# Group 0 from transposed token tiles, its own instruction orders, no warm-up matmuls, and a clip folded into a multiplication

### What is the reference?

```python
xn = (x - mean(x)) / sqrt(var(x) + 1e-5)             # per token, 512 channels
# attention: 16 heads of 32 channels
q, k, v = split(xn @ Wqkv.T + bqkv)
q = elu(q * scale) + 1 ; k = elu(k * scale) + 1 ; v = v * scale
y = q * cumsum(k * v) / clip(sum_head(q * cumsum(k)), 1e-3)
att = y @ Wproj.T + bproj
# ffn: token shift
xr = mu_r * xn + (1 - mu_r) * previous_token(xn)
xk = mu_k * xn + (1 - mu_k) * previous_token(xn)
ffn = sigmoid(xr @ W_r) * (relu(xk @ W_k)**2 @ W_v)
out = x + att + ffn
```

### What does the change do?

Group 0 no longer loads `x_t` into `xn`. Its token tiles are normalised in place, tile by tile; TensorE transposes them (16 transposes of 128x128) into PSUM banks 4 to 7; ScalarE rounds the high part from there, and VectorE makes the low part (`x_low`) and the copy to `xn` (`x_copy`). The products with the shifted token are made in the same banks. The matmuls on zeros are gone. Group 0 has an order of its own on ScalarE, VectorE and GpSimd, and 21 low parts of weights are GpSimd's (13 before), 7 VectorE's (15 before). The loads of `vectors` move from ScalarE's queue to SyncE's. `divide` loses its clip; the last multiplication takes the minimum of the reciprocal and 1/1e-3.

```diff
-WARM_UP = 14
-WARM_KEEP = 4
-W_LO_POOL = [0, 1, 2, 3, 16, 17, 18, 19, 20, 21, 22, 23, 24]
+W_LO_POOL = [0, 1, 2, 3, 4, 5, 8, 9, 10, 11, 12, 13, 14, 15, 16, 17, 19, 21, 23, 25, 27]
+        def x_T(c):
+            return psum[:, FIRST + c]
+        def shift_bank(g, kind, c):
+            return x_T(c) if g == 0 and kind == VEC_MU_K else spare
 # SyncE
             load_tokens(0)
-            load_xt(0, 0)
+            sp.dma_start(vecs[:], vectors).then_inc(vec_loaded, 16)
             load_weights(0)
             load_weights(1)
-            load_xt(0, 1)
 # GpSimd
+            def tile_inverse(t):
+                pool.wait_ge(tile_var, t + 1)
+                pool.tensor_tensor(rstd_col[:, t:t + 1], rstd_col[:, t:t + 1], minus_half[:, 0:1], ALU.pow).then_inc(tile_rstd, 1)
+            for t in range(TILES):
+                tile_inverse(t)
+            for n in range(6):
+                w_low(n)
+            for c in range(CB):
+                xk_low(0, c)
+            w_low(8)
+            w_low(9)
+            times_q(0, 0)
...
+            w_low(16)
+            xr_low(0, 0)
+            xr_low(0, 1)
+            row_rstd(1)
+            xr_low(0, 2)
+            xr_low(0, 3)
+            w_low(17)
+            times_q(0, 2)
+            w_low(19)
+            edge(1)
...
 # ScalarE
+            for n in range(FIRST):
+                w_high(n)
+            for c in range(CB):
+                xs_high(0, c)
...
 # VectorE
+            def tile_normalise(t):
+                dve.wait_ge(tile_rstd, t + 1)
+                dve.tensor_scalar(res[:, t], res[:, t], mean_rstd[:, t:t + 1], mean_rstd[:, TILES + t:TILES + t + 1],
+                                  ALU.subtract, ALU.mult).then_inc(tile_norm, 1)
+            def x_copy(c):
+                dve.wait_ge(xs_hi_done, c + 1)
+                dve.tensor_copy(body(c), x_T(c)).then_inc(xn_done, 1)
+            def x_low(c):
+                hi, lo = s_pair(0)
+                dve.wait_ge(xs_hi_done, c + 1)
+                dve.tensor_tensor(lo[:, c], x_T(c), hi[:, c].bitcast(F32), ALU.subtract).then_inc(xs_lo_done, 1)
 # divide
-                dve.tensor_scalar(den[:], den[:], DENOM_EPS, None, ALU.max).then_inc(clip_done, 1)
-                dve.wait_ge(clip_done, i + 1)
                 dve.reciprocal(rden[:], den[:]).then_inc(rden_done, 1)
...
-                dve.tensor_tensor(kv(e), kv(e), kk(e), ALU.mult).then_inc(y_done, 1)
+                dve.scalar_tensor_tensor(kv(e), kk(e), 1.0 / DENOM_EPS, kv(e), ALU.min, ALU.mult).then_inc(y_done, 1)
 # TensorE
-            pe.wait_ge(zeros_ready, 1)
-            for _ in range(WARM_UP):
-                pe.matmul(psum[:, FIRST], ka_hi[:, 0, 0:P], ka_hi[:, 0], start=True, stop=True)
             pe.wait_ge(ident_ready, 1)
-            for s, made, to_rows in ((0, mean_done, mean_mm), (1, rstd_done, rstd_mm)):
...
+            for t in range(TILES):
+                pe.wait_ge(tile_norm, t + 1)
+                for c in range(CB):
+                    last = pe.transpose(x_T(c)[:, t * P:(t + 1) * P], res[:, t, c * P:(c + 1) * P], ident[:])
+                last.then_inc(tile_T, 1)
```

More of the change, by code:

```diff
@@ L110, in program @@
         scale_b = vecs[:, 6 * CB:6 * CB + 1]
-        mean_col = mean_rstd[:, 0:TILES]
         rstd_col = mean_rstd[:, TILES:2 * TILES]
-        zeros_ready = sem("zeros_ready")
         ident_zero, ident_ready, consts_ready = sem("ident_zero"), sem("ident_ready"), sem("consts_ready")
         vec_loaded, vec_ready = sem("vec_loaded"), sem("vec_ready")
+        tile_mean, tile_rstd, tile_norm, tile_T = sem("tile_mean"), sem("tile_rstd"), sem("tile_norm"), sem("tile_T")
+        tile_var = sem("tile_var")
         w_loaded = [sem(f"w_loaded{n}") for n in range(len(W_BATCHES))]
@@ L168, in vec, with body, earlier @@
             return vecs[:, kind * CB + e:kind * CB + e + 1]
+        def body(c):
+            return xn[:, c, PAD:PAD + G]
+        def earlier(c):
+            return xn[:, c, PAD - 1:PAD - 1 + G]
+        def x_T(c):
+            return psum[:, FIRST + c]
+        def shift_bank(g, kind, c):
+            return x_T(c) if g == 0 and kind == VEC_MU_K else spare
         def k_pair(g):
@@ L193, in load_tokens @@
                 elif g == 1:
-                    sp.wait_ge(stats_done, TILES)
+                    sp.wait_ge(tile_T, TILES)
                 for t in range(TILES):
@@ L198, in load_xt @@
             def load_xt(g, half):
-                sp.dma_start(xn[:, 2 * half:2 * half + 2, PAD:PAD + G], x_t[g][half]).then_inc(xt_loaded[half], 16)
+                sp.dma_start(xn[:, 2 * half:2 * half + 2, PAD:PAD + G], x_t[g][:, 2 * half:2 * half + 2]).then_inc(xt_loaded[half], 16)
             def load_weights(b):
@@ L219, in _ @@
                     sp.wait_ge(out_stored, 16 * CB * g)
-                sp.dma_start(res[:].rearrange("p (h b) k -> p h b k", h=2), x_t[g].rearrange("h p b k -> p h b k")).then_inc(x_loaded, 16)
+                sp.dma_start(res[:], x_t[g]).then_inc(x_loaded, 16)
                 if g < LAST:
@@ L277, in xs_low @@
                 pool.wait_ge(xs_hi_done, CB * g + c + 1)
-                minus_hi(lo[:, c], xn[:, c, PAD:PAD + G], hi[:, c]).then_inc(xs_lo_done, 1)
+                minus_hi(lo[:, c], body(c), hi[:, c]).then_inc(xs_lo_done, 1)
             def ka_low(g, e):
@@ L313, in _ @@
             pool.wait_ge(consts_ready, 1)
[L314 to L320, removed]
+            for t in range(TILES):
+                tile_inverse(t)
+            for n in range(6):
+                w_low(n)
             for c in range(CB):
                 xk_low(0, c)
-            for g in range(GROUPS):
+            w_low(8)
+            w_low(9)
+            times_q(0, 0)
+            w_low(10)
+            w_low(11)
+            times_q(0, 1)
+            w_low(12)
+            ka_low(0, 0)
+            w_low(13)
+            ka_low(0, 1)
+            w_low(14)
+            ka_low(0, 2)
+            w_low(15)
+            ka_low(0, 3)
+            w_low(16)
[8 more added lines that the diff above has]
+            edge(1)
+            w_low(21)
+            y_low(0, 0)
+            times_q(0, 3)
+            w_low(23)
+            y_low(0, 1)
+            w_low(25)
+            y_low(0, 2)
+            w_low(27)
+            y_low(0, 3)
+            add_x(0, 0)
+            for c in range(CB):
+                xs_low(1, c)
+            add_x(0, 1)
+            xk_low(1, 0)
+            xk_low(1, 1)
+            add_x(0, 2)
+            xk_low(1, 2)
+            xk_low(1, 3)
+            add_x(0, 3)
+            for g in range(1, GROUPS):
                 times_q(g, 0)
                 times_q(g, 1)
-                if g == 0:
-                    w_low(16)
                 if g < LAST:
@@ L392, in rstd_row @@
             def rstd_row(g):
-                act.wait_ge(centred, CB * (g + 1))
+                act.wait_ge(centred, CB * g)
                 act.activation(spare, rows[:, 1], ACT.Copy).then_inc(rstd_spare, 1)
             def xk_before(g, c):
-                if c == 0:
+                if g == 0:
+                    act.wait_ge(vec_ready, 1)
+                    act.wait_ge(edge_done, 1)
+                    act.wait_ge(xn_done, c + 1)
+                    act.wait_ge(xs_lo_done, c + 1)
+                elif c == 0:
                     act.wait_ge(edge_done, g + 1)
@@ L403, in xk_before @@
                     act.wait_ge(xk_done, CB * g + c)
-                act.activation(spare, xn[:, c, PAD - 1:PAD - 1 + G], ACT.Copy, scale=rest[:, CB + c:CB + c + 1]).then_inc(xk_prev, 1)
+                act.activation(shift_bank(g, VEC_MU_K, c), earlier(c), ACT.Copy, scale=rest[:, CB + c:CB + c + 1]).then_inc(xk_prev, 1)
             def xk_high(g, c):
@@ L416, in xr_before @@
                     act.wait_ge(xr_done, CB * g + c)
-                act.activation(spare, xn[:, c, PAD - 1:PAD - 1 + G], ACT.Copy, scale=rest[:, c:c + 1]).then_inc(xr_prev, 1)
+                act.activation(spare, earlier(c), ACT.Copy, scale=rest[:, c:c + 1]).then_inc(xr_prev, 1)
             def xr_high(g, c):
@@ L425, in xs_high @@
                 hi, lo = s_pair(g)
-                if c == 0 and g > 0:
+                if g == 0:
+                    act.wait_ge(tile_T, TILES)
+                    round_hi(hi[:, c], x_T(c)).then_inc(xs_hi_done, 1)
+                    return
+                if c == 0:
                     act.wait_ge(mm["r"], CB * g)
                 act.wait_ge(xn_done, CB * g + c + 1)
-                round_hi(hi[:, c], xn[:, c, PAD:PAD + G]).then_inc(xs_hi_done, 1)
+                round_hi(hi[:, c], body(c)).then_inc(xs_hi_done, 1)
             def half_relu(g, e):
@@ L486, in _ @@
-            w_high(8)
-            w_high(9)
-            for g in range(GROUPS):
+            for n in range(FIRST):
+                w_high(n)
+            for c in range(CB):
+                xs_high(0, c)
+            w_high(4)
+            xk_before(0, 0)
+            w_high(5)
+            xk_before(0, 1)
```

(221 more changed lines are left out.)

66 lines of the change are left out of this document (4 added, 62 removed).

### What did one profiled run look like?

The page is one execution under the profiler, slowest core; times in us unless marked ns, Lnnn a source line. Parts: engine busy times, 40 slices in busy tenths (PEclk is TensorE's granted clock), DMA queues, the critical chain, the costliest instruction groups (busy, mean ns, idle before and its releaser), DMA issues.

```text
span 340.1 us, 3911 instructions; the slowest of 8 cores (338.3 to 340.1 us)
## 1 busy us (share of the span) xinstructions
PE 323.8 (95%) x1382; PEld 263.0 (77%) x1382; DVE 217.3 (64%) x330; ACT 159.9 (47%) x259; POOL 192.6 (57%) x175
## 2 busy tenths in 40 slices
PE   6899998689979999999999999999999999999996
PEld 4578886468756888888888888888888888888886
DVE  3669999665962569577852569578742567677112
ACT  1449907981271443963470443963550445852000
POOL 1487437998659136874387037874486028844510
PEclk9569999989998999999999999999999999999999
DMA  7899303203002402304002402203002300000002
GB/s 182 286 324 330 114 1 125 62 3 123 0 2 93 139 18 78 109 0 125 1 0 101 147 0 96 91 1 123 2 16 107 126 0 0 0 3 0 0 32 94
DMA packets 12500, 25.97 MB, mean 76 GB/s; under 512 B 1216, under 2 KB 1472, under 8 KB 12480
## 3 DMA queue, kind: packets, MB, share of 16 engines
q1 hardware_dynamic: 12336, 25.71, 23.2%
q10 hardware_dynamic: 144, 0.01, 0.0%
HBM read 21.51 MB, written 4.21 MB: 76 GB/s over the span
## 4 chain that ended last, share of the span: by engine, by line
PE 67%; DVE 13%; POOL 9%; DMA 5%; ACT 2%; issue 2%; SPq 1%; DVEq 0%; POOLq 0%
PE psum L808 22%; PE psum L810 22%; PE psum L809 22%; DMA xn<-x_t 5%; DVE w_lo L635 3%; POOL pair_lo L248 3%; POOL w_lo L248 2%; POOL ka_lo L248 2%; DVE y_raw L658 1%; ACT psum L404 1%; DVE pair_raw L631 1%; DVE xn L611 1%; DVE xn L621 1%; POOL y_lo L248 1%; POOL res L302 1%
## 5 line engine op out<-in xcount | busy, mean ns | idle before, releaser
L808 PE MATMUL psum<-pair_hi,w_hi 128*128 128x512 f32 x304 | 119.4, 393 | 5.9 <-POOL pair_lo L248 4.8
L809 PE MATMUL psum<-pair_lo,w_hi 128*128 128x512 f32 x304 | 118.8, 391 | 0.0
L810 PE MATMUL psum<-pair_hi,w_lo 128*128 128x512 f32 x304 | 118.8, 391 | 0.0
L808 PEld LDWEIGHTS psum<-pair_hi,w_hi 128*128 128x128 f32 x304 | 57.2, 188 | 20.5 <-issue 5.3
L810 PEld LDWEIGHTS psum<-pair_hi,w_lo 128*128 128x128 f32 x304 | 57.3, 189 | 12.1
L809 PEld LDWEIGHTS psum<-pair_lo,w_hi 128*128 128x128 f32 x304 | 57.4, 189 | 11.5
L248 POOL TENSOR_TENSOR pair_lo<-pair_raw,pair_hi 128x512 fp32r<-128x512 f32 x32 | 42.3, 1337 | 14.6 <-ACT pair_hi L384 14.2
L446 ACT ACTIVATE ex<-psum,vecs 128x512 f32<-128x512 f32 x32 | 24.8, 774 | 52.2 <-PE psum L810 52.2
L658 DVE TENSOR_TENSOR_SCAN y_raw<-ones,carry,psum 128x512 f32<-128x512 f32 x32 | 39.2, 1268 | 0.6
L292 POOL TENSOR_TENSOR y_raw<-y_raw,qq 128x512 f32<-128x512 f32 x16 | 21.1, 1318 | 27.0 <-DVE qq L665 26.4
L289 POOL COPY carry<-y_raw 128x2 f32<-128x2 f32 x16 | 4.0, 253 | 50.8 <-DVE y_raw L658 50.8
(11 more groups left out here) (75 smaller groups left out, 498.1 us busy)
## 6 DMA issues: line engine op xcount, KB each, us to landing
res<-x_tok SPq DMA_DIRECT2D x16, 256.0 KB, 3.7
xn<-x_t SPq DMA_DIRECT2D x8, 512.0 KB, 5.6
res<-x_t SPq DMA_DIRECT2D x4, 1024.0 KB, 5.6
out_t<-res SPq DMA_DIRECT2D x15, 256.0 KB, 2.0
w_raw<-weights SPq DMA_DIRECT2D x3, 1024.0 KB, 16.2
w_raw<-weights SPq DMA_DIRECT2D x2, 1536.0 KB, 21.6
rows<-stat_rows SPq DMA_DIRECT2D x3, 512.0 KB, 3.9
w_raw<-weights SPq DMA_DIRECT2D x2, 512.0 KB, 9.5
```

What stands on the lines that cost most here:

```text
L808: pe.matmul(to, w_hi[:, n, c], hi[:, c], start=(c == 0), stop=False)
L809: pe.matmul(to, w_hi[:, n, c], lo[:, c], start=False, stop=False)
L810: return pe.matmul(to, w_lo[:, n, c], hi[:, c], start=False, stop=(c == CB - 1))
```

### How long did it take before?

| | |
|---|---|
| median of 3 runs | 343.03 us |
| profiled execution, its own time | 342.08 us |
| its span on the slowest core | 340.1 us |
| spans of all 8 cores | 338.3 to 340.1 us |
| PE busy | 323.8 us (95%), 1382 matmuls |
| DVE busy | 217.3 us (64%) |
| POOL busy | 192.6 us (57%) |
| ACT busy | 159.9 us (47%) |
| w_lo on POOL, first 110 us | 16.6 us, 13 instructions, 1285 ns each |
| w_lo on DVE, first 110 us | 15.9 us, 15 instructions, 1078 ns each |
| last DMA of token tiles of group 0 lands | 8.3 us |
| first job matmul; first matmul of the fifth job | 13.9 us; 29.4 us |

### What happened to the run time?

The kernel now needs 4.4% less time.

The kernel after takes 327.88 us (median of 4 runs, 326.56 to 328.70) against 342.78 us before: a ratio of 0.9562 with a 95% interval of 0.9522 to 0.9601, so 14.9 us faster.

A forecast was written before the change was run, and what follows sets the result against it. TensorE was taken to bound the kernel, with the gain in group 0: 343.0 us less 2 us at the start and 6.5 us in the middle gave 334.5 us, range 330 to 341 us (8 in 10).

The forecast's parts named there:

- TensorE bounds the kernel, and the gain lies in group 0: Whole kernel: TensorE hardly stops from 110 us on; winnable time lies in group 0's start (2 us) and middle (9.4 us lost).
- The fifth job would begin 1.9 us earlier, at about 27.5 us: Start of group 0: with all four chunks there, the fifth job starts near 27.5 us, not 29.4; 2 us won.
- 6.5 of 9.4 us of TensorE's stops in the middle of group 0 would come back: Group 0, 60 to 70 and 95 to 110 us: 22 and 20 matmuls short, 9.4 us; new orders return 6.5 us.
- GpSimd's load would decide how much comes back: Middle of group 0: full GpSimd costs 4.8 us of pair_lo waits; about 68 us of work could give 345 us.
- Moving 8 low weight parts from VectorE to GpSimd: Group 0: about 8 us of weight work leaves VectorE; GpSimd gets 10 us more, saves 5 us of operand lows.
- The absence of the matmuls on zeros would cost little: Start: clock was 0.50 from 10 to 20 us despite them, so little cost; the opposite case put it at 2 us.
- The clip would be off the path: The missing clip of the denominator was said to be off the path; no time was counted for it.

### Why was the prediction too small?

The change wins 14.9 us because TensorE's hold-ups in group 0 vanish altogether: between the fifth job (the first behind the four that the start works on together) and the end of group 0 TensorE lost 11.8 to 14.7 us on the eight cores before, and nothing on any core after. Most of that is due to the order in which VectorE, GpSimd and ScalarE take up group 0's work, on top of the new start. With the new start (token tiles transposed by TensorE, no matmuls on zeros) and the folded clip alone the kernel took 338.0 us (one execution); with the new orders of the other work added, and the low weight parts shared between VectorE and GpSimd as before, 326.8 us.

The steps, one by one:

- **TensorE bounds the kernel, and the gain lies in group 0.** Right. Groups 2 and 3 run as before; of the 15.0 us of the spans, 13.9 lie before group 1 and 1.1 inside it, where two short stops fell away.
- **The fifth job would begin 1.9 us earlier, at about 27.5 us.** About right. The median of the cores went from 28.6 to 26.6 us, the range from 27.6 to 29.6 down to 24.3 to 28.4, and on the slowest profiled cores 29.6 us became 28.4. (The 29.4 us from which the forecast started is the start of the last matmul before that job.) The spread was not foreseen: the first job matmul starts at 13.2 to 14.7 us, and on six of eight cores 8 to 14 of the first 48 matmuls ran at half clock, most on the core that began last.
- **6.5 of 9.4 us of TensorE's stops in the middle of group 0 would come back.** This is the step that failed, twice. The loss was counted in two windows only, 60 to 70 and 95 to 110 us. Outside them stood 1.4 us at 58 us, for low weights from VectorE, 1.4 us between 70 and 73 us, 0.6 us at 92 us and 0.5 us behind 110 us, so that the whole was 12.7 us behind the fifth job and 1.1 us in group 1: 13.8 us. And the share that comes back was put at 70%, with no number for the rest, beside a GpSimd that was called full. It came to 100%.
- **GpSimd's load would decide how much comes back.** It does not; what stood first in its order did. With the new start and the old orders GpSimd waited 3.2 us before a low part of weights and did eight more operations before the operand of the receptance job, at 60.8 us, when TensorE stood still for it; with the new orders and the same share of the low parts it reached that operand at 53.4 us. It was no busier from 28 to 50 us than before the change (11.1 and 11.3 us), and TensorE was held up on one core only, by 0.3 us. The second of VectorE's products of the mix, which free banks for TensorE, came 15.6 us sooner in the same pair of kernels, since it no longer stands behind the next group's token shift. Which of the moves gives how much was not separated.
- **Moving 8 low weight parts from VectorE to GpSimd was counted as a cause.** With the new orders it is none: with the old split the kernel takes 326.8 us, with the new one 327.9, and the intervals overlap. With the old orders it does bring a part: 331.3 and 333.8 us in two executions where the old split took 338.0, and the hold-ups fall from 8.8 to 11.5 us to 2.2 to 4.2 us. Either remedy makes slack at the same places.
- **The absence of the matmuls on zeros would cost little.** Right in the time: put back they give 327.8 us in one execution, inside the spread of 326.6 to 328.7 us. But they did lift the clock where they stood: with them six of eight cores had full rate from the first job matmul on, without them two, and only the slowest core, which still ran at half clock there, kept that out of the time. That it cost nothing is luck in part.
- **The clip would be off the path.** Wrong for group 0. With it put back the kernel takes 329.5 us, and all eight cores are held up by 0.5 to 3.9 us, since VectorE then makes the low weights of the job numbered 20 (from 0) too late. Without it that slack is just enough.

The new start and the new orders are worth more together than apart: 4.9 us and 6.5 us alone (the latter with the clip and the new split), 14.9 us together. With the orders on the old start TensorE stopped 1.3 to 4.8 us for low weights of a VectorE that was behind. How much of that is the start's and how much the clip's was not separated; on the slowest core three clips took 3.9 us ahead of a stop of 4.8 us.

### What carries over to other kernels?

When one engine bounds the kernel, list every gap between its instructions over the whole stretch in which it is held up, and not the two windows that look worst; the sum of the gaps is the price. When an engine is full as it is waited for, look at what stands in its order ahead of the operand that is awaited, and at what the first of these waits for: that can matter more than how much work the engine has. And where the orders are tight, take small instructions off the engine that has the least slack, for they are not small when another engine holds them up.

### What did the runs show of the hardware?

A short VectorE instruction grows beside a busy GpSimd. The clip of 128x16 elements takes 0.18 us as a rule, 0.63 us in the median of group 0 on the slowest core of the kernel after with the clip put back, and up to 2.95 us with the new orders on the old start. A low weight part of 128x512 takes 0.68 us alone and in the kernel after up to 1.79 us when GpSimd works at the same time, while an operation with an input in PSUM keeps its 0.68 us. On the slowest core of the kernel after with the clip:

```profile
71.41 1.75 DVE L727 TENSOR_TENSOR w_lo<-w_raw,w_hi 128x512 fp32r<-128x512 f32 x1
73.09 0.68 DVE L779 SCALAR_TENSOR_TENSOR ex<-ex,psum 128x512 f32<-128x512 f32 x1
```

By the Trainium skill, "SBUF — State Buffer", section "SBUF: two separate sides", VectorE and GpSimd share a pair of ports as an exclusive lock: a VectorE operation with two inputs in SBUF waits for the whole of a GpSimd instruction that reads SBUF and started first. The 1.75 us against 0.68 agree with it. Two of the measured instructions lasted longer than one GpSimd operation of 1.3 us: the clip of 2.95 us, over three of them in a row, and a low weight part of 4.17 us on core 4 of the kernel with the new start, the old orders and the new split, begun at 59.7 us, while GpSimd ran five in a row from 57.0 to 63.3 us. There the measurement decides: the wait did not end with one instruction.

The first jobs ran at half clock on some cores and not on others, and the idle time of TensorE just before does not tell which. In the kernel after, core 4 sat idle 1.97 us behind its transposes and had its first matmuls 0.43 us apart, until about 20 us; core 3 sat idle 0.69 us and had them 0.43 us apart too; core 5 sat idle 0.69 us as well and had them at full rate from the first on. Their first job matmuls in the timeline, core 4, then core 3, then core 5:

```profile
14.66 2.07 PE L952 MATMUL psum<-pair_hi,w_hi 128*128 128x512 f32 x4 [1.97 <-ACT pair_hi L423]
16.53 1.05 PE L952 MATMUL psum<-pair_hi,w_lo 128*128 128x512 f32 x2
17.38 1.91 PE L952 MATMUL psum<-pair_lo,w_hi 128*128 128x512 f32 x4
```

```profile
13.23 2.07 PE L952 MATMUL psum<-pair_hi,w_hi 128*128 128x512 f32 x4 [0.69 <-ACT pair_hi L423]
```

```profile
13.28 1.20 PE L952 MATMUL psum<-pair_hi,w_hi 128*128 128x512 f32 x4 [0.69 <-ACT pair_hi L423]
14.31 0.62 PE L952 MATMUL psum<-pair_hi,w_lo 128*128 128x512 f32 x2
14.77 1.07 PE L952 MATMUL psum<-pair_lo,w_hi 128*128 128x512 f32 x4
```

The 48 matmuls of the first four jobs took 13.8 us on core 4, 13.1 us on core 3 and 11.0 us on core 5. In the five kernels with the new start and no matmuls on zeros, 8 of 40 cores had full rate from the first job matmul on; with the matmuls on zeros, 6 of 8. What decides it for a core stays open.

The granted clock reads 1.00 for core 4 from 10 to 20 us all the same; the spacing shows the lower level of 1.2 GHz, so the clock column does not replace a look at the starts. The Trainium skill, "TensorE: Matmul & The Clock Gate", section "Wait — 56ns, not 53.3ns?", gives 426.7 ns between starts of 512 columns at the low level, which agrees, and 215.7 ns at the high one, where these traces have 226.7 ns; here the measurement decides.
